# Attention over a masked graph on one core: two of twelve value blocks as three fp32r products

### What does this kernel compute?

```python
# x (6144, 128) f32, adj (6144, 6144) int32, input (6144, 128) f32, weight (128, 128) f32
anchor_adj = jnp.einsum('md,de,ne->mn', x, weight, input)
scores = jnp.where(adj > 0, anchor_adj, -2**32 + 1)
atten = jax.nn.softmax(scores / 0.07, axis=1)
x = _layernorm(x + atten @ input, axis=-1)
```

### Which lines change?

In each chunk the last two of the 12 value blocks are no longer multiplied in fp32. Their values and probabilities are split into a high part rounded to fp32r and a low part, and three fp32r products (high by high, high by low, low by high) replace the fp32 one. ACT makes the high parts (`values_high` once per chunk of keys, `probs_high` for every chunk), DVE the low parts of the values, POOL the low parts of the probabilities (`probs_low`, after its copies for the next chunk). The low parts are written over the fp32 data by a second name for the same memory. In most chunks POOL copies 7 quadrants instead of 8, ACT still 2, DMA 7 instead of 6. To make room, the result is formed in `x_sb` (no `out_sb`), the low part of the query is written over the loaded `xt_sb`, `summed_t` has one buffer instead of two, and the weights lie in an unused part of `cols_of`; the loads and stores of these tiles wait accordingly (those parts of the diff are left out).

```diff
@@ -41,6 +41,8 @@
     ALL_UNITS = UNITS * PAIRS
     ALL_CHUNKS = CHUNKS * PAIRS
     CHUNK_STEPS = BLOCKS // 2
+    SPLIT = 2
+    PLAIN = BLOCKS - SPLIT
     STEPS = CHUNKS * CHUNK_STEPS
     ALL_STEPS = STEPS * PAIRS
     ALL_GROUPS = GROUPS * ALL_UNITS
...
@@ -62,7 +64,7 @@
             return 7, 4, 5
         if k == ALL_CHUNKS - 1:
             return 5, 3, 3
-        return (5, 2, 2) if k in HELPED else (8, 2, 0)
+        return (5, 2, 2) if k in HELPED else (7, 2, 0)
 
     def by_pool(k):
         return QUADRANTS[: shares(k)[0]]
...
@@ -84,6 +86,12 @@
         def sb(name, shape, dt):
             return ctx.enter_context(nc.sbuf_tensor(name, shape, dt))
 
+        def twice(name, shape):
+
+            at = nc.sbuf_base
+            plain = sb(name, shape, F32)
+            return plain, nc.alloc_sbuf_tensor_at(f"{name}_r", shape, F32R, offset=at)
+
         def psum(name, shape):
             return ctx.enter_context(nc.psum_tensor(name, shape, F32))
 
...
@@ -92,17 +100,17 @@
 
         keys_hi = sb("keys_hi", [P, cols], F32R)
         keys_lo = sb("keys_lo", [P, cols], F32R)
-        values_sb = sb("values_sb", [P, CHUNKS, BLOCKS, P], F32)
+        values_sb, values_lo = twice("values", [P, CHUNKS, BLOCKS, P])
+
+        values_hi = sb("values_hi", [P, CHUNKS, SPLIT, P], F32R)
+        probs_hi = sb("probs_hi", [P, 8, SPLIT * Q], F32R)
         ring = sb("ring", [P, SLOTS, 2, CHUNK], I32)
-        cols_of = sb("cols_of", [P, TURNED, 2, 4, PART], F32)
+        cols_of, cols_lo = twice("cols_of", [P, TURNED, 2, 4, PART])
         query_hi = sb("query_hi", [P, 2, 2 * P], F32R)
-        query_lo = sb("query_lo", [P, 2, 2 * P], F32R)
-        weight_sb = sb("weight_sb", [P, P], F32)
+        xt_sb, query_lo = twice("query_lo", [P, 2, 2 * P])
         identity = sb("identity", [P, P], F32)
-        xt_sb = sb("xt_sb", [P, 2, 2 * P], F32)
         x_sb = sb("x_sb", [P, 2, 2, P], F32)
-        out_sb = sb("out_sb", [P, 2, 2, P], F32)
-        summed_t = sb("summed_t", [P, 2, 2 * P], F32)
+        summed_t = sb("summed_t", [P, 2 * P], F32)
         unit_max = sb("unit_max", [P, 3, 2, CHUNKS], F32)
         unit_sum = sb("unit_sum", [P, 3, 2, CHUNKS], F32)
         row_max = sb("row_max", [P, 3, 2], F32)
...
@@ -175,6 +189,9 @@
         def quadrant(k, a, c):
             return ring[a * Q : (a + 1) * Q, k % SLOTS, :, c * PART : (c + 1) * PART].bitcast(F32)
 
+        def split_columns(cols, k):
+            return cols[:, k % TURNED, :, :, PLAIN * Q :].rearrange("p t a m -> p (t a) m")
+
         def turned(k, a, c):
             return cols_of[c * Q : (c + 1) * Q, k % TURNED, :, a, :]
 
...
@@ -308,16 +324,31 @@
                     if k in HELPED:
                         pe.wait_ge(dve_moved, HELPED.index(k) + 1)
                 for b in (2 * j, 2 * j + 1):
-                    probs = cols_of[:, k % TURNED, :, :, b * Q : (b + 1) * Q].rearrange("p t a m -> p (t a) m")
-                    last = pe.matmul(sum_ps[p % 2][:, 0, :], values_sb[:, k % CHUNKS, b, :], probs,
-                                     start=q == 0 and b == 0, stop=q == STEPS - 1 and b == BLOCKS - 1)
+                    to = sum_ps[p % 2][:, 0, :]
+                    first, end = q == 0 and b == 0, q == STEPS - 1 and b == BLOCKS - 1
+                    if b < PLAIN:
+                        probs = cols_of[:, k % TURNED, :, :, b * Q : (b + 1) * Q].rearrange("p t a m -> p (t a) m")
+                        last = pe.matmul(to, values_sb[:, k % CHUNKS, b, :], probs, start=first, stop=end)
+                        continue
+                    if b == PLAIN:
+                        pe.wait_ge(probs_ready, k + 1)
+                        if k < CHUNKS:
+                            pe.wait_ge(values_ready, k + 1)
+                    n = b - PLAIN
+                    v_hi = values_hi[:, k % CHUNKS, n, :]
+                    v_lo = values_lo[:, k % CHUNKS, b, :]
+                    p_hi = probs_hi[:, :, n * Q : (n + 1) * Q]
+                    p_lo = split_columns(cols_lo, k)[:, :, n * Q : (n + 1) * Q]
+                    pe.matmul(to, v_hi, p_hi, start=first, stop=False)
+                    pe.matmul(to, v_hi, p_lo, start=False, stop=False)
+                    last = pe.matmul(to, v_lo, p_hi, start=False, stop=end)
                 last.then_inc(steps_summed, 1)
 
             def turn_back(p):
                 pe.wait_ge(sum_copied, p + 1)
                 for t in range(2):
                     last = pe.transpose(sum_ps[p % 2][:, 1, t * P : (t + 1) * P],
-                                        summed_t[:, p % 2, t * P : (t + 1) * P], identity[:, :])
+                                        summed_t[:, t * P : (t + 1) * P], identity[:, :])
                 last.then_inc(turned_back, 1)
 
             pe.wait_ge(weight_landed, 16)
...
@@ -373,6 +404,22 @@
                     last = nc.scalar.activation(turned(k, a, c), quadrant(k, a, c), ACT.Copy)
                 last.then_inc(act_moved, 1)
 
+            def values_high(i):
+                act.wait_ge(values_landed[i], 16 * 4)
+                nc.scalar.activation(values_hi[:, i, :, :], values_sb[:, i, PLAIN:, :],
+                                     ACT.Copy).then_inc(values_hi_ready, 1)
+
+            def probs_high(k):
+                if by_dma(k):
+                    act.wait_ge(moved[k % TURNED], moves_landed(k))
+                act.wait_ge(pool_moved, k + 1)
+                act.wait_ge(act_moved, k + 1)
+                if k in HELPED:
+                    act.wait_ge(dve_moved, HELPED.index(k) + 1)
+                if k:
+                    act.wait_ge(steps_summed, CHUNK_STEPS * k)
+                nc.scalar.activation(probs_hi[:, :, :], split_columns(cols_of, k), ACT.Copy).then_inc(probs_hi_ready, 1)
+
             for h in range(3):
                 keys_high(h)
             for g in range(UNITS):
...
@@ -382,11 +429,17 @@
                         keys_high(h)
             for g in range(ALL_UNITS):
                 exp(g)
+                if g % 2 and g >= 5:
+                    if g // 2 - 2 < CHUNKS:
+                        values_high(g // 2 - 2)
+                    probs_high(g // 2 - 2)
                 if g + UNITS < ALL_UNITS:
                     mask(g + UNITS)
                 if g % 2 == 0 and g:
                     move(g // 2 - 1)
             move(ALL_CHUNKS - 1)
+            for k in (ALL_CHUNKS - 2, ALL_CHUNKS - 1):
+                probs_high(k)
 
         @block.vector
         def _(dve):
...
@@ -426,11 +479,16 @@
                     last = nc.vector.tensor_copy(turned(k, a, c), quadrant(k, a, c))
                 last.then_inc(dve_moved, 1)
 
+            def values_low(i):
+                dve.wait_ge(values_hi_ready, i + 1)
+                nc.vector.tensor_tensor(values_lo[:, i, PLAIN:, :], values_sb[:, i, PLAIN:, :],
+                                        values_hi[:, i, :, :].bitcast(F32), ALU.subtract).then_inc(values_ready, 1)
+
             def copy_sum(p):
                 dve.wait_ge(steps_summed, STEPS * (p + 1))
-                if p >= 2:
-                    dve.wait_ge(turned_back, p - 1)
-                nc.vector.tensor_copy(summed_t[:, p % 2, :], sum_ps[p % 2][:, 0, :]).then_inc(sum_copied, 1)
+                if p:
+                    dve.wait_ge(turned_back, p)
+                nc.vector.tensor_copy(summed_t[:, :], sum_ps[p % 2][:, 0, :]).then_inc(sum_copied, 1)
 
             def invert_denom(p):
                 i = p % 2
...
@@ -492,6 +548,8 @@
                     mask_scores(g + UNITS)
                     if g % UNITS == UNITS - 1:
                         bias(g // UNITS + 1)
+                if g % 2 == 0 and 4 <= g < 4 + UNITS:
+                    values_low(g // 2 - 2)
                 if p >= 0 and u == 0:
                     invert_denom(p)
                 if p >= 0 and u == 1:
...
@@ -532,6 +589,8 @@
                 if k >= TURNED:
                     pool.wait_ge(steps_summed, CHUNK_STEPS * (k - TURNED + 1))
 
+                if k >= 2:
+                    pool.wait_ge(probs_ready, k - 1)
                 if k >= 7 and k % CHUNKS == 3:
                     pool.wait_ge(inv_std_ready, k // CHUNKS)
                 if k % CHUNKS == 2 or k == 0:
...
@@ -539,6 +598,12 @@
                 for a, c in by_pool(k):
                     last = nc.gpsimd.tensor_copy(turned(k, a, c), quadrant(k, a, c))
                 last.then_inc(pool_moved, 1)
+
+            def probs_low(k):
+                pool.wait_ge(pool_moved, min(k + 2, ALL_CHUNKS))
+                pool.wait_ge(probs_hi_ready, k + 1)
+                nc.gpsimd.tensor_tensor(split_columns(cols_lo, k), split_columns(cols_of, k),
+                                        probs_hi[:, :, :].bitcast(F32), ALU.subtract).then_inc(probs_ready, 1)
 
             def invert_std(p):
                 i = p % 2
...
@@ -563,10 +628,13 @@
                 load_values(i)
             for k in range(ALL_CHUNKS):
                 move(k)
+                if k:
```

(41 more changed lines are left out.)

### What does the profiler show before the change?

How to read it: one execution, slowest core, us unless ns; L and a number is a source line. 1 busy time by engine, 2 the same in 40 slices (tenths; PEclk the granted TensorE clock), 3 DMA queues, 4 the chain that set the end, 5 groups by cost and what they waited for, 6 DMA issues and landing times.

```text
span 946.1 us, 12484 instructions
## 1 busy us (share of the span) xinstructions
PE 920.8 (97%) x4104; PEld 772.4 (82%) x4104; DVE 749.1 (79%) x914; ACT 751.1 (79%) x784; POOL 683.4 (72%) x875
## 2 busy tenths in 40 slices
PE   6879999999999999999999999999999999999987
PEld 3658888888888888888888888888888888888876
DVE  3897788878878878788788778887887788878885
ACT  4688797797977977978879779789797797797972
POOL 0477867876878778768777786787687867876774
PEclk9989999999999999999999999999999999999999
DMA  8978777877777768767786777686877776877732
GB/s 334 337 199 252 250 240 214 271 232 237 240 249 256 227 208 279 244 223 251 237 260 219 237 253 260 210 270 218 264 222 243 251 246 214 272 226 239 220 95 61
DMA packets 91905, 223.86 MB, mean 237 GB/s; under 512 B 13633, under 2 KB 65729, under 8 KB 91841
## 3 DMA queue, kind: packets, MB, share of 16 engines
q1 hardware_dynamic: 90816, 219.93, 72.4%
q0 software_dynamic: 1024, 3.15, 1.4%
HBM read 163.64 MB, written 3.15 MB: 176 GB/s over the span
## 4 chain that ended last, share of the span: by engine, by line
PE 94%; DVE 2%; DMA 2%; SPq 1%; issue 1%; ACT 0%; POOLq 0%; DVEq 0%; POOL 0%
PE sum_ps L312 51%; PE score_ps L292 14%; PE score_ps L290 14%; PE score_ps L291 14%; DMA ring<-inputs_t_dram 2%; DVE ring L404 1%; PE sum_ps L319 1%; PE sum_ps L272 1%; DVE ring L419 1%; SPq L216 0%; ACT ring L364 0%; DVE cols_of L426 0%; DMA cols_of<-ring 0%; SPq L225 0%; ACT cols_of L373 0%
## 5 line engine op out<-in xcount | busy, mean ns | idle before, releaser
L540 POOL COPY cols_of<-ring 32x768 f32<-32x768 f32 x755 | 624.2, 827 | 212.1 <-DVE ring L419 181.0
L312 PE MATMUL sum_ps<-cols_of,values_sb 128*128 128x256 f32 x2304 | 586.3, 379 | 2.6 <-DMA cols_of<-ring 2.6
L312 PEld LDWEIGHTS sum_ps<-cols_of,values_sb 128*128 128x128 f32 x2304 | 435.7, 189 | 82.8 <-issue 2.9
L364 ACT ACTIVATE ring<-ring,exp_bias 128x1536 f32<-128x1536 f32 x192 | 301.7, 1572 | 144.5 <-DVE exp_bias L414 142.2
L419 DVE STREAM_TRANSPOSE ring<-ring 128x1536 f32<-128x1536 f32 x192 | 339.6, 1769 | 83.2 <-ACT ring L364 83.1
L404 DVE CUSTOM_DVE_ANT_0 ring<-score_ps,ring 128x1536 f32<-128x1536 f32 x192 | 333.2, 1735 | 39.4 <-PE score_ps L292 36.4
L290 PE MATMUL score_ps<-keys_hi,query_hi 128*128 128x512 f32 x576 | 328.8, 571 | 9.5 <-DVE unit_max L404 9.5
L357 ACT ACTIVATE ring<-ring 128x1536 f32<-128x1536 int32 x192 | 282.5, 1472 | 11.9 <-DMA ring<-adj_dram 11.9
L292 PE MATMUL score_ps<-keys_hi,query_lo 128*128 128x512 f32 x576 | 227.9, 396 | 0.0
L291 PE MATMUL score_ps<-keys_lo,query_hi 128*128 128x512 f32 x576 | 226.2, 393 | 0.0
L373 ACT ACTIVATE cols_of<-ring 32x768 f32<-32x768 f32 x195 | 164.3, 842 | 8.1 <-DVE ring L419 4.8
(11 more groups left out here) (24 smaller groups left out, 135.4 us busy)
## 6 DMA issues: line engine op xcount, KB each, us to landing
ring<-adj_dram SPq DMA_DIRECT2D x178, 768.0 KB, 5.8
cols_of<-ring SPq DMA_DIRECT2D x572, 96.0 KB, 2.2
ring<-adj_dram SPq DMA_DIRECT2D x7, 1536.0 KB, 19.0
xt_sb<-x_t_dram SPq DMA_DIRECT2D x24, 128.0 KB, 5.8
values_sb<-values_dram POOLq DMA_DIRECT2D x16, 192.0 KB, 14.7
x_sb<-x_dram SPq DMA_DIRECT2D x24, 128.0 KB, 5.9
out_dram<-out_sb SPq DMA_DIRECT2D x24, 128.0 KB, 6.1
ring<-inputs_t_dram SPq DMA_DIRECT2D x3, 768.0 KB, 15.7
```

The source lines that it names most:

```text
L312: last = pe.matmul(sum_ps[p % 2][:, 0, :], values_sb[:, k % CHUNKS, b, :], probs, start=q == 0 and b == 0, stop=q == STEPS - 1 and b == BL ...
L364: nc.scalar.activation(unit(g), unit(g), ACT.Exp, bias=exp_bias[:, p % 3, t : t + 1], scale=SCALE, accum_out=unit_sum[:, p % 3, t, c : c + ...
L540: last = nc.gpsimd.tensor_copy(turned(k, a, c), quadrant(k, a, c))
```

### What were the times without the change?

| quantity | before |
|---|---|
| time, median of 3 runs (lowest to highest) | 947.52 us (946.72 to 948.33) |
| profiled execution: its own time / its span | 947.93 us / 946.1 us |
| mean granted TensorE clock | 0.994 of full speed |
| busy share PE / DVE / ACT / POOL | 97% / 79% / 79% / 72% |
| chain of waits, share by engine | PE 94%, DVE 2%, DMA 2% |
| value products (line 312), PE busy | 586.3 us in 2304 records |
| score products (lines 290 to 292), PE busy | 328.8, 226.2 and 227.9 us |
| POOL quadrant copies (line 540) | 755 of 827 ns |

### Faster or slower?

Run time went down by 0.74%.

The changed kernel took 940.59 us (median of 4 runs, 940.27 to 941.25), against 947.86 us for the kernel before in the same comparison: a ratio of 0.9926, 95% interval 0.9909 to 0.9943, or 7.3 us less. The profiled execution has a span of 939.4 us against 946.1 us.

The account below looks back on a forecast made before the run. TensorE was taken to bound the kernel (97% busy, 94% of the chain of waits). From 947.5 us, minus 12.5 for cheaper products, plus 1.5 at the end, gave about 936 us, range 929 to 953.

Parts of the forecast that it names:

- The main cause: TensorE: 192 value blocks as three fp32r products, 0.36 to 0.37 us instead of 0.43, take 12 to 13 us off.
- The strongest way to slower: TensorE: weight loads not hidden behind 256 columns, products 0.19 us apart, adding 27 us, 974 us; chance of slower 0.23.
- The added work: Per chunk, off the critical path: ScalarE copy some 0.6 us, POOL subtraction about 1.4 us less one 0.83 us copy.
- the tightest place: Once per pair, behind the new row maximum: parts ready about 536.5, TensorE wants them at 537.7; about 1 us remains, no stall.
- The term that was mis-sized: At the kernel's end, the next to last chunk's split waits for the last chunk's copies: 1 to 2 us.

### Why was the prediction nearly right?

**The main cause: cheaper products on the engine that bounds the kernel.** The prediction took TensorE as the bound, and priced two value blocks of each chunk as three fp32r products at about 0.12 us each instead of one fp32 product at 0.43 us: 12 to 13 us off the path. That held. In the trace the fp32r products start 0.12 us apart, the step that has them fell from 1.56 to 1.41 us, and between the first turn-back and the 22nd (one turn-back ends each pair of query tiles) the kernel is 12.3 us shorter, 0.15 us for each of 84 chunks, or 14 us over all 96. With all the added work and waits kept, but plain products in place of the fp32r ones, the kernel took 952.09 us instead of 940.59: slower than before the change. With POOL's smaller share alone, in the kernel before, it took 947.31 us against 947.44, no change. So the gain is TensorE's products and nothing else.

**The strongest way to slower did not come.** It was that weight loads would not hide behind products of 256 columns, since each load is listed at 0.19 us. The argument against it was two loads seen 0.11 us apart. In the trace after, the products, each with its own load, follow each other in 0.12 us, so the listed 0.19 us is not what a load costs the stream. The Trainium skill, "TensorE: Matmul & The Clock Gate", section "LDWEIGHTS (loading the stationary operand)", gives the time of a load as the number of its columns over 1.2 GHz, which for 128 columns makes an estimate of 107 ns; the spacing of 0.12 us leaves room for it.

**The added work stays off the path in the middle.** Predicted were 0.6 us on ACT and 1.4 us on POOL per chunk, with about 1 us left at the tightest place. Measured were 0.615 and 1.29 us; at that place, once per pair, behind the exponentials that wait for a new row maximum, POOL's low part was done at 530.94 us and TensorE's first product with it began at 532.29, so 1.35 us were left. TensorE waited for nothing from 110 to 890 us.

**The term that was mis-sized is the end.** The prediction put 1 to 2 us there, for the next to last chunk's split behind the last chunk's copies. That wait is real (2.02 us), but it is one of four, 5.8 us in all, against a single wait of 2.6 us before. With no scores left TensorE takes about 5 us per chunk. POOL, with five copies and a subtraction in one queue, delivers a low part every 6.1 to 7.3 us, which makes three of the waits, 3.2 us. The longest, 2.6 us, comes at the place that had 1.35 us left in the middle: there POOL was idle for 1.48 us itself, since ACT makes the high part only behind the exponential of a pair that waits for its row maximum. TensorE's clock also fell to 1.2 GHz twice behind these waits (granted 0.76 and 0.73 of full speed in stretches of 6.5 and 6.4 us), and once before the change (0.68 in 5.4 us).

From the 22nd turn-back on the kernel is 4.4 us longer than before. With the last six chunks left unsplit it took 935.83 us, 4.8 us less than the change as made. With all of it kept but POOL's subtractions in these chunks cut from 1.29 to 0.22 us, it took 936.59 us, 4.0 us less, and its end was as long as before the change (53.5 us against 53.6). So the time of the subtractions, with the waits and the low clock that follow, is most of what was lost at the end. What ACT's high parts and their place in its queue are worth by themselves was not isolated: with the subtractions cut, a wait of 1.5 us stays at the place behind the row maximum, and the unsplit end, which is 0.8 us faster still, also gives up about 0.9 us of cheaper products in its six chunks.

**A small term was not in the sum.** The first turn-back comes 1.2 us later than before. The four kernels with the split have it at 103.8 to 104.4 us, the two without at 102.9 and 103.2. One wait of 0.6 us for a first low part is part of it in the changed kernel, and the granted clock of the first 61 us is lower (0.89 against 0.94). The clock is not the whole of it: with POOL's smaller share alone it was 0.92, and the first turn-back came earliest of all, at 102.9. What brings the delay about was not isolated.

The sum then reads: 1.2 - 12.3 + 4.4 = -6.7 us, which is the difference of the two spans; forecast were -12.5 + 1.5. By chunks, at 0.147 us each, the products gave 14.1 us over the whole kernel, more than forecast, and of this the start (4 chunks) took back 1.8 us and the end (8 chunks) 5.6. The direction and the mechanism were right. The time came 4.6 us above the forecast figure, because the end cost nearly four times the 1.5 us put there and the start was not in the sum; that the products gave more than forecast made up for a part of it.

### What carries over to other kernels?

Price a product by the distance between starts in a stream like the new one, not by its listed duration, and check the engines that feed it for slack at the tightest place of the period. Then work out the end separately: work that hides behind the bounding engine in the middle comes out when that engine has less to do per step, and orders that are harmless there come to the front: here POOL's (next chunk's copies, then this chunk's split) became the pace, and ACT's (an exponential, then the high part) the longest wait. Other orders were not tried. Leaving the last few steps in the old form can be worth more than the cheaper step saves there; here it turned 7 us of gain into nearly 12.

### What did the runs show of the hardware?

An fp32r product of 128x128 by 128x256, each with new weights, takes 0.12 us in a stream at the full granted clock, against 0.23 us for 512 columns and 0.43 us for a plain fp32 product of 256 columns; so three of the first are still cheaper than one of the last, by 0.07 us. That a wait of 2.0 us in front of TensorE was followed by 6.4 us at a granted clock of 0.73 was not expected. It is not regular: in the run with the unsplit end a wait of 2.9 us was followed by five microseconds at the full clock, and so was one of 2.4 us in the run with POOL's smaller share alone. Why is left open.
